# Weight matrices and x laid out partition by partition in DRAM

**Profiler page.** The page is one execution under the profiler, slowest core; times in us unless marked ns, Lnnn a source line. Parts: engine busy times, 40 slices in busy tenths (PEclk is TensorE's granted clock), DMA queues, the critical chain, the costliest instruction groups (busy, mean ns, idle before and its releaser), DMA issues. The chain is left out here.

```text
span 2033.9 us, 30226 instructions; the slowest of 8 cores (2011.0 to 2033.9 us)
## 1 busy us (share of the span) xinstructions
PE 1652.7 (81%) x10299; PEld 834.9 (41%) x10299; DVE 699.5 (34%) x1323; ACT 749.0 (37%) x1490; POOL 446.2 (22%) x427
## 2 busy tenths in 40 slices
PE   1778979997999871687999998589989979898791
PEld 0434434443444331444545553434444435444340
DVE  4283112111211125445554343472222212122267
ACT  2512322222223211356777666412433334333220
POOL 1002111111111103244543344002121111110163
PEclk9898989999999895898999997799999989999895
DMA  9997999999999989369987889974888796978598
GB/s 246 227 123 143 200 195 238 183 200 190 233 180 210 188 185 221 121 114 150 149 145 111 100 105 191 176 97 158 264 182 270 236 230 210 210 247 168 191 334 296
DMA packets 129130, 387.35 MB, mean 190 GB/s; under 512 B 11093, under 2 KB 11349, under 8 KB 124856
## 3 DMA queue, kind: packets, MB, share of 16 engines
q0 software_dynamic: 94944, 221.39, 63.7%
q1 hardware_dynamic: 31816, 154.94, 21.1%
q10 hardware_dynamic: 2192, 8.65, 1.4%
HBM read 431.80 MB, written 138.02 MB: 280 GB/s over the span
## 5 line engine op out<-in xcount | busy, mean ns | idle before, releaser
L525 PE MATMUL bk<-m,m 128*128 128x512 bf16 (+2 forms) x2112 | 431.9, 366 | 32.9 <-issue 19.9
L542 PE MATMUL bk<-m,m 128*128 128x512 bf16 x1888 | 443.8, 389 | 17.0 <-DVE m L987 13.5
L987 DVE COPY m<-bk 128x512 f32<-128x512 f32 x270 | 181.3, 689 | 458.9 <-PE bk L542 291.0
L525 PEld LDWEIGHTS bk<-m,m 128*128 128x128 bf16 x2112 | 200.5, 100 | 253.9 <-issue 59.1
L542 PEld LDWEIGHTS bk<-m,m 128*128 128x128 bf16 x1888 | 183.4, 100 | 229.9 <-issue 46.2
L678 ACT ACTIVATE m<-bk,m 128x512 bf16<-128x512 f32 (+1 forms) x264 | 173.9, 660 | 276.1 <-PE bk L525 275.3
L746 ACT COPY m<-bk 128x1024 bf16<-128x1024 bf16 x135 | 135.0, 1014 | 335.0 <-PE bk L652 335.0
L1067 POOL DMA_INDIRECT m<-zd,m x105 | 101.5, 967 | 430.0 <-PE bk L652 238.1
L996 DVE TENSOR_TENSOR m<-bk,m 128x512 f32<-128x512 f32 (+1 forms) x66 | 42.2, 686 | 379.5 <-PE bk L668 379.5
L1391 PE MATMUL bk<-m,m 128*128 128x256 bf16 (+1 forms) x1088 | 134.4, 280 | 30.5 <-ACT m L1527 14.9
L1663 POOL TENSOR_TENSOR m<-m,m 128x768 bf16<-128x768 bf16 x64 | 105.3, 1645 | 191.3 <-DVE m L1640 191.3
(11 more groups left out here) (169 smaller groups left out, 1674.5 us busy)
## 6 DMA issues: line engine op xcount, KB each, us to landing
m<-eW POOLq DMA_DIRECT2D x38, 2048.0 KB, 30.6
Yd<-m SPq DMA_DIRECT2D x135, 512.0 KB, 8.1
m<-wb SPq DMA_DIRECT2D x30, 2048.0 KB, 12.8
wb<-eW POOLq DMA_DIRECT2D x72, 512.0 KB, 10.8
m<-x ACTq DMA_DIRECT2D x4, 2048.0 KB, 23.1
zd<-m SPq DMA_DIRECT2D x32, 256.0 KB, 10.2
wb<-eW POOLq DMA_DIRECT2D x4, 2048.0 KB, 66.2
out<-m SPq DMA_DIRECT2D x16, 512.0 KB, 6.8
```

Of the source, the lines that this page charges most:

```text
L525: mm = pe.matmul(bank[2 + n % 2][:, 0:w], wt[:, c, dh * P:(dh + 1) * P], XT[:, c, 0:w] if subs[i][2] == 4 else XT5[:, c, :], start=(c == 0 ...
L542: mm = pe.matmul(ybank[q % 3], H[:, c, b * P:b * P + P], wt[:, c, 512 * n:512 * n + 512], start=(c == 0), stop=(c == DC - 1))
L987: v.tensor_copy(Ys[yb % 2][:, 512 * n:512 * n + 512], ybank[q % 3]).then_inc(*yev.up((ps, q)))
```

**Starting point.**

| What | Value |
|---|---|
| Time, median of 3 | 2040.23 us (2036.32 to 2059.98) |
| Profiled execution: span of the slowest core, core 1 | 2033.9 us |
| Spans of the 8 cores in it | 2011.0 to 2033.9 us |
| TensorE busy (granted clock of the 8 cores 0.914 to 0.919 of full) | 1652.7 us, 81% |
| VectorE, ScalarE, GpSimd busy | 699.5, 749.0, 446.2 us |
| First expert pass, 300 to 500 us: TensorE busy | 187.39 of 200 us |
| The same stretch: DMA engines' share, rate | 1.02, 204 GB/s |
| Attention, 900 to 1100 us: TensorE busy, DMA share | 174.42 of 200 us, 0.90 |
| Second pass, 1500 to 1800 us: TensorE busy, DMA share | 265.55 of 300 us, 0.83 |

**Reference program.**

```python
def ffn(x):      # x: [16384, 1024]; D = H = 1024, 15 experts, 3 per token
    shared = relu(x @ sW1 + sb1) @ sW2 + sb2
    probs = softmax(x @ router_W + router_b)
    top_p, top_i = top_k(probs, 3)
    cw = zeros(n, 15); cw[i, top_i] = top_p
    h = relu(einsum('nd,edh->neh', x, eW1) + eb1)
    ye = einsum('neh,ehd->ned', h, eW2) + eb2
    return shared + einsum('ned,ne->nd', ye, cw)

x = x + 0.5 * ffn(layernorm(x))
x = x + attention(layernorm(x))   # 16 heads of 64, each query sees keys within 32 tokens
x = x + 0.5 * ffn(layernorm(x))   # the same weights as the first time
```

**Modification.** The host stores every 1024 x 1024 matrix so that what partition p of the ring needs (rows p, p + 128, ... of the matrix) is one contiguous run of 8192 float32, 32 KB. The loads then read one run for each partition where they read 8 rows of 4 KB. A conversion copies 32 partitions' runs instead of 2 of 8 row blocks of all 128 partitions; the bytes are the same. x is stored as [128, 17, 1024], so that one load of four blocks reads 16 KB for each partition. The order of issues and all waits stay as they are.

```diff
--- before.py
+++ after.py
@@ emit: the tensors in DRAM @@
-    x = nc.dram_tensor("x", [TX, D], F32, kind="ExternalInput").ap()
+    x = nc.dram_tensor("x", [P, 17, D], F32, kind="ExternalInput").ap()
...
-    WqT = nc.dram_tensor("WqT", [D, D], F32, kind="ExternalInput").ap()
+    WqT = nc.dram_tensor("WqT", [P, DC * D], F32, kind="ExternalInput").ap()
...
-    eW1 = nc.dram_tensor("eW1", [NE, D, D], F32, kind="ExternalInput").ap()
-    eW2 = nc.dram_tensor("eW2", [NE, D, D], F32, kind="ExternalInput").ap()
+    eW1 = nc.dram_tensor("eW1", [NE, P, DC * D], F32, kind="ExternalInput").ap()
+    eW2 = nc.dram_tensor("eW2", [NE, P, DC * D], F32, kind="ExternalInput").ap()
@@ convert @@
-            g.dma_start(wb[e, m].rearrange("p (c n) -> p c n", n=D)[:, c0:c0 + cn, :],
-                        W[e].rearrange("(c p) n -> p c n", p=P)[:, c0:c0 + cn, :]
-                        ).then_inc(*cvt[e].up("end", 16))
+            a, b = 16 * c0, 16 * (c0 + cn)
+            g.dma_start(wb[e, m, a:b, :], W[e, a:b, :]).then_inc(*cvt[e].up("end", 16))
@@ issue_w @@
-            g.dma_start(ring[:, u % 4], src.rearrange("(c p) n -> p c n", p=P)).then_inc(*wl[u % 4].up(u, 16))
+            g.dma_start(ring[:, u % 4].rearrange("p c n -> p (c n)"), src).then_inc(*wl[u % 4].up(u, 16))
@@ act_prog of ffn @@
-                        s.dma_start(R[:, 4 * g:4 * g + 4, :],
-                                    x[512 * g:512 * g + 512, :].rearrange("(j p) d -> p j d", p=P)
+                        s.dma_start(R[:, 4 * g:4 * g + 4, :].rearrange("p j d -> p (j d)"),
+                                    x[:, 4 * g:4 * g + 4, :].rearrange("p j d -> p (j d)")
                                     ).then_inc(*xs[g].up("x", 16))
-                    s.dma_start(R[0:2 * HALO, 16, :], x[TOWN:TX, :]).then_inc(*xs[4].up("x", 16))
+                    s.dma_start(R[0:2 * HALO, 16, :], x[0:2 * HALO, 16, :]).then_inc(*xs[4].up("x", 16))
@@ prep_inputs (host) @@
+    def rows(w):
+        return np.ascontiguousarray(w.reshape(DC, P, D).transpose(1, 0, 2).reshape(P, DC * D))
+
+    def stacks(w):
+        return np.ascontiguousarray(w.reshape(NE, DC, P, D).transpose(0, 2, 1, 3).reshape(NE, P, DC * D))
...
-        "eW1": np.asarray(L0_ffn_eW1, f),
-        "eW2": np.asarray(L0_ffn_eW2, f),
+        "eW1": stacks(np.asarray(L0_ffn_eW1, f)),
+        "eW2": stacks(np.asarray(L0_ffn_eW2, f)),
...
-        m["x"] = xc
+        m["x"] = np.ascontiguousarray(xc.reshape(17, P, D).transpose(1, 0, 2))
```

More of the change, by code:

```diff
@@ L98, in emit @@
     masks = nc.dram_tensor("masks", [P, 3, 192], F32, kind="ExternalInput").ap()
-    WqT = nc.dram_tensor("WqT", [D, D], F32, kind="ExternalInput").ap()
-    WkT = nc.dram_tensor("WkT", [D, D], F32, kind="ExternalInput").ap()
-    WvT = nc.dram_tensor("WvT", [D, D], F32, kind="ExternalInput").ap()
-    WoT = nc.dram_tensor("WoT", [D, D], F32, kind="ExternalInput").ap()
+    WqT = nc.dram_tensor("WqT", [P, DC * D], F32, kind="ExternalInput").ap()
+    WkT = nc.dram_tensor("WkT", [P, DC * D], F32, kind="ExternalInput").ap()
+    WvT = nc.dram_tensor("WvT", [P, DC * D], F32, kind="ExternalInput").ap()
+    WoT = nc.dram_tensor("WoT", [P, DC * D], F32, kind="ExternalInput").ap()
     colb = nc.dram_tensor("colb", [P, 24], F32, kind="ExternalInput").ap()
@@ L107, in emit @@
     rbias = nc.dram_tensor("rbias", [NE], F32, kind="ExternalInput").ap()
-    sW1 = nc.dram_tensor("sW1", [D, D], F32, kind="ExternalInput").ap()
-    sW2 = nc.dram_tensor("sW2", [D, D], F32, kind="ExternalInput").ap()
+    sW1 = nc.dram_tensor("sW1", [P, DC * D], F32, kind="ExternalInput").ap()
+    sW2 = nc.dram_tensor("sW2", [P, DC * D], F32, kind="ExternalInput").ap()
     sb2 = nc.dram_tensor("sb2", [1, D], F32, kind="ExternalInput").ap()
-    eW1 = nc.dram_tensor("eW1", [NE, D, D], F32, kind="ExternalInput").ap()
-    eW2 = nc.dram_tensor("eW2", [NE, D, D], F32, kind="ExternalInput").ap()
+    eW1 = nc.dram_tensor("eW1", [NE, P, DC * D], F32, kind="ExternalInput").ap()
+    eW2 = nc.dram_tensor("eW2", [NE, P, DC * D], F32, kind="ExternalInput").ap()
     eb1 = nc.dram_tensor("eb1", [P, DC * NE], F32, kind="ExternalInput").ap()
@@ L1124, in _ @@
                             for m, W in ((2, eW1), (3, eW2)):
-                                g.dma_start(ring[:, m], W[e].rearrange("(c p) n -> p c n", p=P)
-                                            ).then_inc(*fbw.up((ps, e), 16))
+                                g.dma_start(ring[:, m].rearrange("p c n -> p (c n)"), W[e]).then_inc(*fbw.up((ps, e), 16))
                     @blk.sync
@@ L1882, in cols @@
         return np.asarray(b, f).reshape(DC, P).T
+    def rows(w):
+        return np.ascontiguousarray(w.reshape(DC, P, D).transpose(1, 0, 2).reshape(P, DC * D))
+    def stacks(w):
+        return np.ascontiguousarray(w.reshape(NE, DC, P, D).transpose(0, 2, 1, 3).reshape(NE, P, DC * D))
     eb1 = np.asarray(L0_ffn_eb1, f).reshape(NE, DC, P).transpose(2, 1, 0)
     common = {
[L1886 to L1889, removed]
+        "WqT": rows(np.asarray(L0_attn_Wq, f).T),
+        "WkT": rows(np.asarray(L0_attn_Wk, f).T),
+        "WvT": rows(np.asarray(L0_attn_Wv, f).T),
+        "WoT": rows(np.asarray(L0_attn_Wo, f).T),
         "colb": np.ascontiguousarray(np.concatenate(
@@ L1895, in prep_inputs @@
         "rbias": np.asarray(L0_ffn_router_b, f),
-        "sW1": np.asarray(L0_ffn_sW1, f),
-        "sW2": np.asarray(L0_ffn_sW2, f),
+        "sW1": rows(np.asarray(L0_ffn_sW1, f)),
+        "sW2": rows(np.asarray(L0_ffn_sW2, f)),
         "sb2": np.asarray(L0_ffn_sb2, f).reshape(1, D),
-        "eW1": np.asarray(L0_ffn_eW1, f),
-        "eW2": np.asarray(L0_ffn_eW2, f),
+        "eW1": stacks(np.asarray(L0_ffn_eW1, f)),
+        "eW2": stacks(np.asarray(L0_ffn_eW2, f)),
         "eb1": np.ascontiguousarray(eb1.reshape(P, DC * NE)),
@@ L1907, in prep_inputs @@
         a = c * TOWN
-        xc = np.zeros((TX, D), f)
+        xc = np.zeros((17 * P, D), f)
         xc[0:TOWN] = x[a:a + TOWN]
```

**Predicted.** The first expert pass was taken as the bound, with TensorE close to continuously busy and the DMA engines as full. 2040 - 14 (gathers and stores) - 2 (x's load) = 2024 us, range 1985 to 2090.

**Outcome.** The edit cost 4.5% of the run time.

The changed kernel took 2132.21 us (median of 5 runs, 2116.63 to 2292.92); the kernel before took 2059.98 us beside it (5 runs). The ratio, 1.0449 with a 95% interval of 1.0362 to 1.0537, compares only the undisturbed runs of either, so it isn't the quotient of the two medians. The change makes the kernel 4 to 5% slower; the forecast was 2024 us, a small gain.

A forecast was written before the change was run, and what follows sets the result against it.

The forecast's parts named there:

- The change removes packets and not bytes: First expert pass, weight loads: same bytes in runs of 32 KB; a gain only if a long run costs less per byte.
- The gathers, the copies and the first shared weight hold up TensorE by 57.9 us: TensorE's DMA waits: 34.2, 13.5 and 10.2 us, 2.8% of the time, the plain gain's ceiling; a quarter, 14 us, expected.
- The stores get through a little sooner: Gathers and output stores: a shorter queue ahead of them was to bring a quarter of the ceiling, 14 us.
- The strongest way to the other side: First expert pass: store pieces wait 1.7 us per run, 4 us per weight reaches TensorE, kernel about 2150 us.
- slower by over 2%: Whole kernel: outcome given chance 0.20, beside 0.62 for within 2% and 0.18 for faster by over 2%.
- x's load in longer runs gives 2 us: Start of the kernel: the first load of x, in longer runs, may give 2 us more.
- Attention and the second pass change little: Attention and second pass: most weights come already converted, so little changes there; no size given.

**Why the prediction was wrong.**

The main cause of the measured 4.5%: while both queues have work, each DMA engine takes one packet from each in turn (154 and 154 packets in 47 to 60 us of the changed kernel), so the long runs that GpSimd's queue now holds made every small packet of SyncE's queue wait for a whole run of 32 KB, about 1.5 us instead of 0.22 us. With the weights at the new places and cut into runs of 4, 8, 16 and 32 KB, gaps between them, the kernel took 1.003, 1.008, 1.031 and 1.039 of the time before (1.045 with the change as it was made); 4 and 32 KB had the same 34 KB from partition to partition, so it is the length and not the place. The loss fell in two places: the stores of normalized rows to zd, so that the first gather came at 222.6 us instead of 162.7, and the stores of the experts' outputs to Yd in the first pass: from the first gather to the load of an attention matrix (WkT) near the pass's end it took 565.8 us instead of 535.2. Of the 81.2 us by which core 1's span grew, 59.9 came before the first gather and 30.6 in that pass; the rest of the kernel gave 9.3 back.

Point by point:

- *The change removes packets and not bytes, and a gain comes only if long runs cost less per byte.* Right, and they do: in 300 to 700 us GpSimd's queue used 68.4% of the engines' time for 50.29 MB, before 80.5% for 51.81 MB, some 12% less per byte. A weight landed in 17.4 us instead of 32.7.
- *The gathers, the copies and the first shared weight hold up TensorE by 57.9 us, of which a quarter comes back.* For two of the three it was too low: the gathers' 34.2 us fell to 3.6 and the shared weight's 10.2 us went, 40.8 us in all. The third, the copies that wait for a free store buffer, went the other way, from 13.5 to 78.3 us. At runs of 8 KB most of the gathers' gain was there already (8.2 us left).
- *The stores get through a little sooner, because the queue ahead of them is shorter.* This is the step that failed. The stores are not behind the weights; they are in another queue and share the engines by turns, and what counts for them is how long one turn of the other queue is. Between 60 and 72 us of the changed kernel both queues had 129 packets, 1.95 MB in one and 0.20 MB in the other. The Trainium skill, "DMA: Bandwidth & Descriptors", section "Queues, rings and completion order", has each engine go round robin between the queues that have work. The trace agrees on the turns. The section also has an engine drain a packet of typically about 9 to 17 descriptors before it switches; here the measurement decides, and it differs: between 47 and 60 us, where SyncE's queue held pieces of 128 bytes and less, the counts of the profile's packets were 154 and 154, and 16 and 16 in the 2 us from 53 to 55, one small piece to one long run.
- *The strongest way to the other side: 1.7 us for each run, up to 12 us more per weight, 4 us of it on TensorE for each of 28 weights, 2150 us.* This was the mechanism, but slower by over 2% was given a chance of 0.20 when its condition, engines that finish one run before they turn, decided the outcome. Its parts: a turn was 1.47 us (forecast 1.7), VectorE's longest wait for a store in 300 to 700 us went from 6.4 to 11.8 us (forecast up to 12 more), and TensorE's wait for the copies was 64.8 us more over the span (forecast 112). That 2150 is near the 2132 measured is in part luck: this term was put too high, and the start, which it left out, filled the difference.
- *What it left out is the start.* Before the first gather GpSimd's queue holds four weights and the conversion of an expert, while SyncE's queue holds the stores of normalized rows to zd, with only four buffers behind them. The four stores issued in 47 to 60 us took 63.1 us to land, where 9.9 us was usual before. ScalarE waited 64.4 us there for stores (before 13.4), and TensorE's wait for its rows went from 65.2 to 131.8 us; 17.4 us of that are the first wait, which x's load in longer runs prolonged. With 4 KB pieces for these loads alone the first gather came at 168.0 us and the kernel took 1.023 of before (interval 1.011 to 1.035), about half of the loss. The longest entry of TensorE's list before, these 65.2 us, stood in no term of the sum: its line names ScalarE, and the loads and stores stand one step behind.
- *x's load in longer runs gives 2 us.* No run shows a gain: the runs of 16 KB held up the small constants, and VectorE's first wait went from 16.7 to 34.1 us. With x alone put back that wait was 16.7 us again, but the first gather came only 5.9 us sooner than with the whole change and the kernel still took 1.035 of before, since the stores of zd were then what was late.
- *Attention and the second pass change little, because most weights come already converted.* Little changed: from the issue of WkT to the end core 1 took 1326.7 us, before 1336.0. The reason wasn't tested, and it fits the second pass only: attention is where most conversions run, with the long runs.

**What to carry to other kernels.**

When transfers on one queue are made longer, look at what the other queues carry: where engines turn after each piece, a small store pays one long piece for each of its own pieces, and a store with few buffers behind it can stop an engine. Count how many pieces of the small transfer land on one engine, multiply by the time of one long piece, and compare with the slack that its buffers give. Weights that are hidden behind a ring gain nothing by landing sooner (only the gathers in the same queue did), so run length can be chosen for the neighbours: here 4 KB cost nothing that can be told from noise, and 8 KB 0.8%.

**What the runs showed of the hardware.**

- Engines alternate between the two queues piece by piece, with pieces of 128 bytes against runs of 32 KB: 154 and 154 packets in 47 to 60 us, with 0.01 MB on one queue and 2.20 MB on the other. Against joined runs of 64 KB it was 32 and 32 in 90 to 100 us, and a turn took 4.8 us.
- Rows of 4 KB, converted on the way to 2 KB, are near what long runs reach in the same engines: 80.5% for 51.81 MB against 68.4% for 50.29 MB in 300 to 700 us. The gain of long runs is there, but it is 12%, not a multiple.
- A weight's time to landing halved (32.7 to 17.4 us in 300 to 700 us) while the engine time per byte fell by 12% only. The rest may be a larger share (by turns, a queue with longer pieces takes more of each engine) or less queueing of one weight behind another. No run parts the two.
